# Expert blocks with first-layer weights in fixed buffers and the second layer two blocks behind; feed-forward result in token rows, root scaling on ScalarE

## The diff under test

In `blocks`, VectorE reads the expert number into a register of its own and copies that expert's first weights (128 x 512) into `first_w`, one of two buffers. The first layer takes 128-column pieces of `first_w` as the stationary operand and `rows_t` as the moving one, so that the hidden values come out transposed. ScalarE's Silu writes them to `hid_t` directly. The four transposes and VectorE's copy of `hid_t` are gone, and the second layer runs two steps behind.

In the feed-forward part the second layer takes `hid_f` as the stationary operand, so that the result comes out in token rows; the ScalarE operation that wrote `sum_f` and the transpose of `sum_f` are gone, and the bias `ffb2` is added into row `b2` once at the start. VectorE's part of that stage moves to an earlier place in the slot. The mean of squares goes from VectorE to a ScalarE Square with accumulation, the scaling `xn_f` from VectorE to ScalarE (between the two `prob_t` copies), and GpSimd adds EPS in an instruction of its own.

```diff
...
@@ -443,7 +445,9 @@
                 if pr is not None:
                     wait_own(pool, f_ms, pr)
                     wait_own(pool, f_xn, pr, 2)
-                    pool.tensor_tensor(rrms_f[:, pr.p, :], meansq_f[:, pr.p, :], half_neg[:, :], ALU.pow)\
+                    pool.tensor_tensor(rest_f[:, pr.p, :], meansq_f[:, pr.p, :], eps[:, :], ALU.add).then_inc(f_me, 1)
+                    wait_own(pool, f_me, pr)
+                    pool.tensor_tensor(rrms_f[:, pr.p, :], rest_f[:, pr.p, :], half_neg[:, :], ALU.pow)\
                         .then_inc(f_rr, 1)
 
                 pr = follows(at, OFF_FN, FF)
...
@@ -584,7 +588,7 @@
                 if pr is not None:
                     wait_own(pe, f_r, pr)
                     for c in range(HC):
-                        mm = pe.matmul(ps[:, B_F, 0:TOK], ffw2[:, 0, c, :], hid_f[:, pr.p, c, :], start=c == 0, stop=c == HC - 1)
+                        mm = pe.matmul(ps[:, B_F, 0:D], hid_f[:, pr.p, c, :], ffw2[:, 0, c, :], start=c == 0, stop=c == HC - 1)
                     mm.then_inc(f_acc, 1)
                 pr = follows(at, OFF_L3, LAST)
                 if pr is not None:
@@ -609,10 +613,6 @@
                 pr = at(OFF_XT)
                 if pr is not None:
                     wait_pair(pe, norm_d, pr)
-                    if pr.phase == FF or pr.phase == FF + 1:
-                        done = follows(at, OFF_FN, FF)
-                        if done is not None:
-                            wait_own(pe, f_y, done)
                     done = follows(at, OFF_FB, FF)
                     if done is not None:
                         wait_own(pe, f_xn, done)
@@ -669,11 +669,6 @@
                         if before is not None:
                             wait_own(pe, f_xt, before)
 
-                    done = follows(at, OFF_FY, FF)
-                    if done is not None:
-                        wait_own(pe, f_o, done)
-                        pe.transpose(ps[:, B_OUT, TURN], sum_f[:, done.p, :], ident).then_inc(f_turn, 1)
-
                     pe.matmul(ps[:, B_OUT, OUT], heads_t[:, pr.p, :], wat[:, pr.phase, 3, :], start=True, stop=True)\
                         .then_inc(out_d, 1)
 
@@ -682,7 +677,7 @@
                     x = x_t[:, bass.ds(pr.i * TOK, TOK)]
                     if isinstance(pr.i, int) and pr.i == 0:
                         pe.wait_ge(loaded["ff"], 32)
-                    wait_own(pe, f_o, pr, 1)
+                    wait_own(pe, f_y, pr, 1)
                     wait_pair(pe, xt_e, pr)
                     for c in range(HC):
                         mm = pe.matmul(ps[:, B_F, c * 128:(c + 1) * 128], ffw1[:, 0, c * 128:(c + 1) * 128], x,
@@ -779,7 +774,7 @@
                 pe.wait_ge(s_act, HC * NT)
                 pe.wait_ge(s_res, NT)
                 expert = {}
-                for s in range(NB + 3):
+                for s in range(NB + 2):
                     j = s
                     if j < NB:
                         expert[j] = pe.value_load(weight_of[0:1, j:j + 1], min_val=1, max_val=E)
@@ -789,15 +784,18 @@
                         pe.transpose(ps[:, B_XT[j % 2], 0:128], rows_in[:, j % LOOK, 0:D], ident).then_inc(b_xt, 1)
                     j = s - 1
                     if 0 <= j < NB:
+                        pe.wait_ge(b_w, j + 1)
                         pe.wait_ge(b_xs, j + 1)
                         if j >= 2:
                             pe.wait_ge(b_act, j - 1)
-                        pe.matmul(ps[:, B_H[j % 2], :], rows_t[:, j % 2, :],
-                                  mow1[:, bass.ds(expert[j], 1), :].rearrange("k e h -> k (e h)"), start=True, stop=True)\
-                            .then_inc(b_h, 1)
-                    j = s - 3
+                        for c in range(HC):
+                            mm = pe.matmul(ps[:, B_H[j % 2], c * 128:(c + 1) * 128],
+                                           first_w[:, j % 2, c * 128:(c + 1) * 128],
+                                           rows_t[:, j % 2, :], start=True, stop=True)
+                        mm.then_inc(b_h, 1)
+                    j = s - 2
                     if j >= 0:
-                        pe.wait_ge(b_te, j + 1)
+                        pe.wait_ge(b_act, j + 1)
                         if j >= 2:
                             pe.wait_ge(b_y, j - 1)
                         e = expert.pop(j)
@@ -806,14 +804,6 @@
                                            mow2[:, bass.ds(e, 1), c * 128:(c + 1) * 128].rearrange("k e d -> k (e d)"),
                                            start=c == 0, stop=c == HC - 1)
                         mm.then_inc(b_acc, 1)
-                    j = s - 2
-                    if 0 <= j < NB:
-                        pe.wait_ge(b_act, j + 1)
-                        if j >= 2:
-                            pe.wait_ge(b_te, j - 1)
-                        for c in range(HC):
-                            mm = pe.transpose(ps[:, B_HT[j % 2], c * 128:(c + 1) * 128], hid[:, j % 2, c * 128:(c + 1) * 128], ident)
-                        mm.then_inc(b_t, 1)
 
             def back(k):
 
@@ -850,7 +840,7 @@
             def clear(pr):
 
                 if isinstance(pr.i, int) and pr.i == 0 and pr.phase == 0:
-                    act.wait_ge(set_zero, 6)
+                    act.wait_ge(set_zero, 7)
                 n = pr.i * SPAN if pr.phase == 0 else pr.i * SPAN + NP * SPAN
                 act.dma_start(sorted_rows[bass.ds(n, SPAN), :].rearrange("(p k) d -> p k d", p=32), zero_rows[:, :, :])\
                     .then_inc(set_rows, 16)
@@ -860,11 +850,6 @@
                 pr = at(OFF_PROJ)
                 if pr is not None and pr.phase < 2:
                     clear(pr)
-                pr = follows(at, OFF_FY, FF)
-                if pr is not None:
-                    wait_own(act, f_acc, pr)
-                    wait_own(act, f_turn, pr, 2)
-                    act.activation(sum_f[:, pr.p, :], ps[:, B_F, 0:TOK], ACT.Identity, bias=v("ffb2")).then_inc(f_o, 1)
                 pr = follows(at, OFF_L3, LAST)
                 if pr is not None:
                     wait_own(act, l_acc, pr)
@@ -878,6 +863,16 @@
                     wait_pair(act, pv_d, pr, 2)
                     wait_pair(act, pt0_d, pr)
                     act.activation(prob_t[:, p, 0, 0:w], ps[:, 2 * p, 0:w], ACT.Copy).then_inc(pt0_e, 1)
+                pr = follows(at, OFF_FB, FF)
+                if pr is not None:
+                    p = pr.p
+                    wait_own(act, f_rr, pr)
+                    wait_own(act, f_back, pr, 2)
+                    act.activation(xn_f[:, p, :], w_f[:, p, :], ACT.Copy, scale=rrms_f[:, p, :]).then_inc(f_xn, 1)
+                pr = at(OFF_PV)
+                if pr is not None:
+                    p = pr.p
+                    w = 128 * (heads(pr) // 4)
                     wait_pair(act, pt1_d, pr)
                     act.activation(prob_t[:, p, 1, 0:w], ps[:, 2 * p + 1, 0:w], ACT.Copy).then_inc(pt1_e, 1)
 
@@ -954,6 +949,13 @@
                                 src.rearrange("r (bq d) -> r bq d", d=16), ACT.Copy)
                     ins.then_inc(v_e, 1)
 
+                pr = follows(at, OFF_FN, FF)
+                if pr is not None:
+                    p = pr.p
+                    wait_own(act, f_w, pr)
+                    wait_own(act, f_rr, pr, 2)
+                    act.activation(sq_f[:, p, :], w_f[:, p, :], ACT.Square, scale=D ** -0.5, accum_out=meansq_f[:, p, :])\
+                        .then_inc(f_ms, 1)
                 pr = follows(at, OFF_R1, RO)
                 if pr is not None:
                     wait_own(act, r_gap, pr)
@@ -993,8 +995,8 @@
                     if j >= 0:
                         act.wait_ge(b_h, j + 1)
                         if j >= 2:
-                            act.wait_ge(b_t, j - 1)
-                        act.activation(hid[:, j % 2, :], ps[:, B_H[j % 2], :], ACT.Silu).then_inc(b_act, 1)
+                            act.wait_ge(b_acc, j - 1)
+                        act.activation(hid_t[:, j % 2, :], ps[:, B_H[j % 2], :], ACT.Silu).then_inc(b_act, 1)
 
             def fetch(k):
 
@@ -1039,10 +1041,11 @@
                 dve.wait_ge(set_bias, 1)
 
                 dve.tensor_tensor(row_bias[:, 1, :], row_bias[:, 1, :], rows[:, ROW["b1"], :], ALU.add).then_inc(set_bias, 1)
+                dve.tensor_tensor(rows[:, ROW["b2"], :], rows[:, ROW["b2"], :], rows[:, ROW["ffb2"], :], ALU.add).then_inc(set_bias, 1)
                 dve.wait_ge(loaded["x_tok"], 16)
                 dve.tensor_tensor(x_tok[:, :, :], x_tok[:, :, :], row_bias[:, 0:1, :].broadcast_to([128, NP, D]), ALU.add)\
                     .then_inc(set_bias, 1)
-                dve.wait_ge(set_bias, 3)
+                dve.wait_ge(set_bias, 4)
 
             def slot(at):
 
@@ -1072,12 +1075,19 @@
                     wait_own(dve, f_z, pr, 2)
                     dve.tensor_scalar(n_f[:, p, :], y_f[:, p, :], mom_f[:, p, 0:1], rstd_f[:, p, :],
```

(87 more changed lines are left out.)

## What the kernel has to compute

```python
# layer 0, after its two attentions
ff = jax.nn.relu(x @ ff_w1 + ff_b1) @ ff_w2 + ff_b2      # 128 -> 512 -> 128
x = _ln(x + ff, ln3_g, ln3_b)
# layer 1 begins with a root-mean-square norm of that x
xn = rmsnorm(x, norm1_w)                                 # w * (x * rsqrt(mean(x*x) + EPS))
...
# mixture of experts, E = 8 experts, K = 2 for each token
sh = silu(xf @ sh_w1.T) @ sh_w2.T                        # shared expert
topk_vals, topk_idx = jax.lax.top_k(xf @ gate_w.T, K)
gates = (zeros).at[arange(n)[:, None], topk_idx].set(softmax(topk_vals))
h = silu(einsum('nd,ehd->neh', xf, exp_w1))              # 128 -> 512
eo = einsum('neh,edh->ned', h, exp_w2)                   # 512 -> 128
return sh + einsum('ned,ne->nd', eo, gates)
```

## Where the time went without the edit

| what | before |
|---|---|
| median of 3 runs | 751.35 us (750.5 to 751.66) |
| the profiled execution, its own time | 758.92 us |
| span of the profiled execution | 757.1 us |
| mean granted TensorE clock | 0.953 |
| TensorE busy, share of the span | 685.2 us, 91% |
| VectorE busy | 532.5 us, 70% |
| ScalarE busy | 449.6 us, 59% |
| GpSimd busy | 317.3 us, 42% |
| VectorE `rows_out` (L1269) | 39 of 351 ns, 13.7 us |
| chain that ended last: TensorE's share | 79% |

### Profiler output for the unedited kernel

The page is one execution under the profiler, slowest core; times in us unless marked ns, Lnnn a source line. Parts: engine busy times, 40 slices in busy tenths (PEclk is TensorE's granted clock), DMA queues, the critical chain, the costliest instruction groups (busy, mean ns, idle before and its releaser), DMA issues.

```text
span 757.1 us, 26752 instructions
## 1 busy us (share of the span) xinstructions
PE 685.2 (91%) x9408; PEld 468.5 (62%) x9408; DVE 532.5 (70%) x1306; ACT 449.6 (59%) x1242; POOL 317.3 (42%) x523
## 2 busy tenths in 40 slices
PE   1999999999999999999997688999974889999996
PEld 1566666777777666666665366777752456666764
DVE  0599899798998888788886331444431589998884
ACT  1477777777767777777665322434321567677884
POOL 2244444466666533333775630433442154443110
PEclk9999999999999999999997599999995699999998
DMA  8333434222432311111110001112105011111110
GB/s 255 101 90 93 99 91 99 64 68 62 106 111 84 90 44 31 44 40 38 55 41 19 31 27 25 45 53 56 47 28 146 26 30 43 31 33 34 47 41 26
DMA packets 60047, 47.25 MB, mean 62 GB/s; under 512 B 7834, under 2 KB 54430, under 8 KB 58801
## 3 DMA queue, kind: packets, MB, share of 16 engines
q1 hardware_dynamic: 53152, 28.57, 13.5%
q10 hardware_dynamic: 4528, 13.18, 7.2%
q0 software_dynamic: 2272, 4.24, 1.7%
HBM read 25.34 MB, written 14.79 MB: 53 GB/s over the span
## 4 chain that ended last, share of the span: by engine, by line
PE 79%; issue 8%; DVE 5%; ACT 4%; DMA 2%; ACTq 1%; POOL 1%; SPq 0%; DVEq 0%; POOLq 0%
PE ps L565 14%; PE ps L602 12%; PE ps L735 6%; PE ps L795 5%; PE ps L805 5%; PE ps L743 5%; PE ps L655 4%; PE ps L677 4%; PE ps L643 4%; PE ps L716 3%; PE ps L763 2%; PE ps L815 2%; PE ps L587 2%; PE ps L656 2%; PE ps L773 2%
## 5 line engine op out<-in xcount | busy, mean ns | idle before, releaser
L1088 DVE TENSOR_REDUCE top<-ps 128x16 f32<-128x1024 f32 (+1 forms) x96 | 108.8, 1133 | 42.3 <-PE ps L565 41.2
L495 POOL TENSOR_TENSOR k_by_j<-k_t,cst 128x512 f32<-128x512 f32 (+1 forms) x96 | 95.4, 994 | 81.2 <-ACT k_t L912 44.8
L487 POOL TENSOR_TENSOR rstd<-spread,half_neg 128x1 f32<-128x1 f32 x80 | 44.7, 558 | 194.5 <-DVE spread L1181 111.9
L565 PE MATMUL ps<-k_by_j,q_t 32*64 32x256 f32 (+1 forms) x1536 | 124.3, 394 | 1.3 <-issue 0.2
L602 PE MATMUL ps<-cst,prob 128*128 128x128 f32 x704 | 119.8, 291 | 1.2 <-ACT prob L933 1.0
L602 PEld LDWEIGHTS ps<-cst,prob 128*128 128x128 f32 x704 | 76.8, 143 | 61.3 <-issue 44.8
L1104 DVE TENSOR_TENSOR prob<-ps,top 128x1024 f32<-128x1024 f32 (+1 forms) x96 | 108.3, 1128 | 0.7
L933 ACT ACTIVATE prob<-prob 128x1024 f32<-128x1024 f32 (+1 forms) x96 | 94.8, 987 | 22.2 <-DVE prob L1104 22.1
L1054 DVE RECIPROCAL inv<-ps 128x128 f32<-128x128 f32 x96 | 91.7, 955 | 18.6 <-PE ps L743 17.6
L882 ACT ACTIVATE prob_t<-ps 128x512 f32<-128x512 f32 (+1 forms) x96 | 53.9, 562 | 44.9 <-PE ps L602 44.6
L524 POOL DMA_INDIRECT expert_out<-rows_out,rows_in x39 | 38.3, 983 | 85.3 <-DVE rows_out L1269 85.3
(11 more groups left out here) (157 smaller groups left out, 1270.8 us busy)
## 6 DMA issues: line engine op xcount, KB each, us to landing
sorted_rows<-zero_rows ACTq DMA_DIRECT2D x32, 276.2 KB, 2.7
stage_m<-in_m SPq DMA_DIRECT2D x80, 64.0 KB
stage_x<-x_t SPq DMA_DIRECT2D x80, 64.0 KB
mow<-in_mow SPq DMA_DIRECT2D x18, 256.0 KB, 3.0
stage_kv<-in_ctx_t SPq DMA_DIRECT2D x64, 64.0 KB
rows_in<-sorted_rows SPq DMA_DIRECT2D x39, 65.0 KB
wat<-in_wat ACTq DMA_DIRECT2D x1, 1280.0 KB, 7.6
stage_x<-in_x_t SPq DMA_DIRECT2D x16, 64.0 KB
```

The lines of the kernel that those rows point to most:

```text
L495: pool.tensor_tensor(k_by_j[:, p, 0:nj, :], k_t[:, p:p + 1, :].broadcast_to([128, nj, TOK]), cst[:, cj:cj + nj].unsqueeze(2).broadcast_to( ...
L565: mm = pe.matmul(ps[S * b:S * b + S, 2 * p + bank, r * nj * S:(r + 1) * nj * S].rearrange("p (h k) -> p h k", k=S), q_t[rows_g, p, S * b:S ...
L1088: dve.tensor_reduce(top[:, p, 0:nh].rearrange("p (b h) -> p b h", b=2), sc, AX.X, ALU.max).then_inc(top_d, 1)
```

## Expected

TensorE was taken to bound the block stage. From 751.35 us, 17 us for the blocks, 1 us for the drain and 2.5 us for the feed-forward part were subtracted, giving 731 us, range 723 to 743.

## Measured

The kernel now needs 3.2% less time.

The changed kernel takes 727.94 us (median of 4 runs, 725.26 to 729.69) against 751.5 us (4 runs, 750.5 to 752.35): a ratio of 0.968, 95% interval 0.9654 to 0.9707, so 23.6 us less.

A forecast was written before the change was run, and what follows sets the result against it.

The forecast's parts named there:

- TensorE bounds the blocks, and its work is counted from start to start: Expert blocks: TensorE's start-to-start work sets the pace, going from 2.39 to 1.89 us a block.
- Four first-layer products of 128 columns cost like the second layer: Expert blocks, first layer: four 128-column products hold TensorE 0.89 us instead of 0.96.
- Of 0.50 us a block only 0.44 would arrive, as the waits between engines get tighter, so 17 us: 39 expert blocks: 0.50 us each would be 19.5 us; 0.44 counted for tighter waits, so 17 us.
- 1 us for the shorter drain: End of the block stage: a shorter pipeline drain saves 1 us.
- VectorE's new copy is as large as the old one but has most of a block of slack: Expert blocks, VectorE: weight copy replaces the same-size 0.69 us `hid_t` copy, with most of a block before it is needed.
- The register load of VectorE could close its loop at 2.5 us, if it cost 1 us: VectorE's block loop: +4 us, with feed-forward slots 0.1 us longer giving 757 us; chance of slower 0.05.
- 0.15 us a slot in the feed-forward part, 2.5 us: Feed-forward part, 16 slots: one transpose (about 0.11 us) and a 0.37 us `sum_f` wait go; 2.5 us saved in all.

The follow-up runs named there:

- The block part alone: The kernel before with the change's `blocks` part and its buffers only, feed-forward part as before: 731.12 us, ratio 0.9724.
- the feed-forward part alone: The kernel before with the feed-forward part of the change only, blocks as before: 750.92 us, ratio 0.999.
- the five variants between: Block part only 731.12 us; feed-forward part only 750.92; changed kernel with four transposes put back 746.67, weights copied twice 727.34, second layer three blocks behind 730.18.

## Afterwards

### Why the prediction was right, and which of its terms were off

The kernel was forecast at 731 us and took 727.94. The main cause of the gain is that TensorE, which bounds the stage of the 39 expert blocks, no longer transposes the hidden values in four pieces for each block. Those four transposes held it 0.43 us, and with them alone put back, unread and unwaited for, the changed kernel took 746.67 us, 18.7 more.

- *TensorE bounds the blocks, and its work is counted from start to start.* Right. The forecast of 1.89 us a block, from 0.89 for each layer and 0.11 for the row transpose, is what the trace shows, and no gap is left. The printed durations (1.06, 1.06 and 0.27 us) would have given 2.39 for the same block, since they overlap.
- *Four first-layer products of 128 columns cost like the second layer.* Right: 0.90 us, where the one product over 512 columns had taken 0.96.
- *Of 0.50 us a block only 0.44 would arrive, as the waits between engines get tighter, so 17 us.* Too small. The 2.39 us was read from one step; others took 2.50 (519.59 to 522.09), and the last 34 steps took 2.44 each (473.06 to 556.17). After, the last 34 took 1.90 each (463.78 to 528.24). With the transposes put back alone they took 2.33: so 0.44 of the 0.55 us are the transposes, and 0.11 belong to the rest of the change. Of these, 0.06 are the first layer's (0.95 us on average before, 0.89 after); the other 0.05 are short uneven gaps before the first layer and inside the second, and what made them stays open. The stretch between the first and the last row transpose shrank by 20.1 us, 0.53 us a step, of which 1.4 us fell in the first four steps, where the kernel before had some low clock (granted clock 0.73 from 465 to 470 us). No new wait took anything back.
- *1 us for the shorter drain.* This term was the most mis-sized: 4.5 us in the trace. Behind the last row transpose the kernel before had little else to do, so its chain was exposed. The second layer stood idle for 0.86 us, twice, while VectorE copied the hidden values (0.69 us each):

```profile
562.04 1.13 PE L805 MATMUL ps<-mow,hid_t 128*128 x8 [0.86 <-DVE hid_t L1276]
...
564.46 1.13 PE L805 MATMUL ps<-mow,hid_t 128*128 x8 [0.86 <-DVE hid_t L1276]
```

  Those waits are 1.7 us of the 4.5 by the profile's idle times, 2.0 us from start to start. The shorter distance between the layers gives about 1 us (with the second layer put back to three blocks behind, the drain was 5.6 us instead of 4.6), the transposes 1.1 us (with them put back it was 5.7), and some 0.4 us is not assigned.
- *VectorE's new copy is as large as the old one but has most of a block of slack.* Right on the slack: with the weights copied twice in each block the kernel took 727.34 us, no change. Wrong on the size: 427 ns, not 692; the new copy reads on-chip memory (SBUF), the old one read the accumulator banks (PSUM). The Trainium skill gives a reason on its page "VectorE: DVE Perf Modes", section "Why PSUM operands drop a tier": the double rate for float32 needs both read ports of SBUF, and PSUM has only one for this engine. The trace agrees in direction, 427 against 692 ns for 128 x 512 float32, but the ratio is 1.6 and not 2. A part of each duration that does not grow with the size would explain that: `rows_out`, with a quarter of the columns and also read from the accumulator banks, took 351 ns, half of 692 and not a quarter.
- *The register load of VectorE could close its loop at 2.5 us, if it cost 1 us.* It cost 0.40 us (the idle time before each copy; with the weights copied twice only the copy right behind the load had it), too little: register load, copy, `rows_out` and the waits between fit into 1.89 us.
- *0.15 us a slot in the feed-forward part, 2.5 us: one transpose less for TensorE, and with it a wait of 0.37 us for ScalarE's `sum_f`.* The size was near: fifteen slots took 2.1 us less on TensorE, 0.14 us each. The wait for `sum_f` was not there; the 0.37 us is how long ScalarE's operation took. In the kernel before:

```profile
182.97 0.37 ACT L867 ACTIVATE sum_f<-ps,vec 128x128 f32<-128x128 f32 x1 [0.34 <-PE ps L587]
...
186.04 0.30 PE L675 MATMUL ps<-cst,sum_f 128*128 128x128 f32 x1 [0.25 <-ACT x_t L902]
186.18 0.39 PE L677 MATMUL ps<-wat,heads_t 128*128 128x128 f32 x2
```

  `sum_f` was ready 2.7 us before its transpose, which held TensorE 0.14 us; the 0.25 us of waiting, 12 times in the 16 slots, was for another copy of ScalarE, `x_t`. In the slot at 179 to 187 us the stretch from the projection of keys (L656) to the feed-forward first layer shrank from 0.99 to 0.71 us, and some 0.1 us was lost again earlier in the slot, where the scaling now stands between the two `prob_t` copies. How the net 0.14 us divides between the transpose and that wait was not tested. Timed alone, the feed-forward part took the kernel from 751.57 to 750.92 us, an interval that includes zero and ends at 2.1 us. So its gain is in the traces, and its worth at the end lies between nothing and 2 us.

The total came out within 3.1 us of the forecast partly by luck: the block stage and its drain gave 24.6 us in the traces instead of 18, and a part of that was lost elsewhere. The block part alone gained 20.5 us, the feed-forward part alone 0.7, both together 23.6, which the intervals allow; the traces' stretches give 24.6 + 2.0. Two stretches at low clock can hide differences of this size. They are read here from seven traces: before, changed, and the five variants between.

One lies behind the blocks. From the last start of the second layer to the end, the three kernels with a block of 2.33 us or more took 191.6 to 191.9 us, the four with a block of 1.89 us 192.6 to 195.1 (the changed kernel 192.8). In all seven the granted clock stood at 0.50 (1.2 GHz) from 6 to 30 us behind that start, after TensorE had been idle; from 30 to 40 us it averaged 0.74 to 0.76 in the three and 0.58 to 0.71 in the four. So about 1 to 3 us of the blocks' gain seem to be given back there; why the clock rose later was not tested.

The other lies between the router's first product and the first block. In the kernel before the granted clock was 0.61 from 402 to 404 us, after TensorE had been busy for only 0.99 us of the 2 before, and 0.50 from 410 to 431; in the changed kernel it was 0.89 from 404 to 406, with TensorE busy for 0.65 us of those 2, and 0.50 from 406 to 428. The whole stretch took 126.0 us in the profiled execution of before (most of its 7.4 us over the median) and 118.1 to 121.6 us in the other six, in no order with what was changed. Such differences are as large as what is missing, and the traces at hand don't settle them further.

### What to carry to other kernels

Where an engine bounds a loop, add up what its instructions hold it from start to start, and take that as the loop's time as long as the other engines' chains are shorter. Do so over many steps, not one: here one step showed 2.39 us and the mean was 2.44. Work that a change of operand roles made needless (the transposes, once the weights were the stationary operand and the result came out turned) arrived in full in this loop. The copy into a fixed buffer was free, because it fell on an engine with slack; putting the suspected work back with no one waiting for it, and doubling the new copy, are two cheap runs that tell both. Look at the drain of a pipeline by itself: there the latency that the steady state hides is paid, and it can be several steps' worth.

### What the runs showed of the hardware

- A float32 transpose of 128 x 128 holds TensorE about 0.11 us when several follow each other (four in 0.43 to 0.44 us), and a float32 product with 128 moving columns 0.22 us (four in 0.89), though the profile prints 273 to 275 ns for each of the instructions. Four products over 128 columns held it 0.90 us, one over 512 columns 0.96.
- The Trainium skill's page "TensorE: Matmul & The Clock Gate", section "Part 4: PE-mode transpose", notes that a transpose's result goes to PSUM, so that a copy by VectorE has to follow. In this kernel that copy cost VectorE 692 ns a block, hidden in the steady state and exposed only in the drain.
- A register load from on-chip memory shows on VectorE as 0.40 us of idle time before the instruction that uses the register.
- A VectorE copy of 128 x 512 float32 took 427 ns from on-chip memory (SBUF) and 692 ns from the accumulator banks (PSUM).
- On ScalarE, Square with accumulation is two instructions (310 and 186 ns for 128 x 128), and on GpSimd an addition of 128 x 1 took 190 ns where the power took some 550.
